# Second layer of a routed graph network: aggregation issued one tile ahead of the transform, and the means' transpose moved from TensorE to VectorE

### Which function is being tuned?

```python
def sage_conv(h, W_l, b_l, W_r):
    aggr = jax.ops.segment_sum(h[src], dst, num_segments=n) * inv_deg
    return aggr @ W_l + b_l + h @ W_r
for e in range(4):
    h = x                                    # 1250 nodes x 512
    for l in range(2):
        h = jax.nn.relu(sage_conv(h, Wl[e, l], bl[e, l], Wr[e, l]))
    expert_outs.append(h)
sel = jnp.take_along_axis(jnp.stack(expert_outs, axis=1), top_i[:, :, None], axis=1)
out = jnp.sum(sel * top_v[:, :, None], axis=1)
```

### Which lines change?

TensorE now issues `neighbours(i + 1)` and `turn_rows(i + 2)` before `transformed(i)`, with two PSUM banks for the sums. The scaled means are evicted in plain order and VectorE turns them by 16 transposes of 32 partitions x 128 columns (`turn_pieces`), each from one partition quarter to another. The own rows of tiles 0 to 2 come by one gather each and are turned in the same 16 pieces; later tiles keep four gathers and one transpose. The TensorE transposes of means and of tile 0's own rows are gone. Every expert gets at least one tile. Buffers are moved so that the third tile's counts can be gathered earlier.

```diff
             def mean(i):
                 act.wait_ge(*agg_done(i + 1))
-                a.activation(quartered(agn[:]), in_quarters(ps[:, 4, :]), ACT.Copy, scale=rec[:, i, 4:5]
-                             ).then_inc(agn_ready.sem, 1)
+                a.activation(agn[:], ps[:, 3 + i % 2, :], ACT.Copy, scale=rec[:, i, 4:5]).then_inc(agn_ready.sem, 1)
 
             def mean_high(i):
-                act.wait_ge(*agg_turned(i + 2 if i > 0 else 1))
-                copy(aggT[0], ps[:, 5, :].rearrange("p (c n) -> p c n", n=S)
-                     ).then_inc(aggT_hi_ready.sem, 1)
-
+                act.wait_ge(*agn_turned(i + 1))
+                copy(aggT[0], aT_f[:].rearrange("p (k n) -> p k n", k=KC)).then_inc(aggT_hi_ready.sem, 1)
+
+            mean(0)
+            mean_high(0)
             for i in range(NT):
-                if i > 0:
-                    turned_high(i)
+                if i == 0:
+                    turned_high(0)
+                else:
+                    turned_high(i)
                     gated(i - 1)
-                mean(i)
-                mean_high(i)
-                if i == 0:
-                    turned_high(i)
+                    mean_high(i)
+                if i + 1 < NT:
+                    mean(i + 1)
             gated(NT - 1)
...
-            def order_hidden():
-
-                dve.wait_ge(*hrow_in[0](16))
-                v.tensor_copy(quartered(hT_f[:]), in_quarters(by_row(hrow[0]))).then_inc(hrow_used.sem, 1)
+            def turn_pieces(o, rows):
+                for q in range(RQ):
+                    for r in range(RQ):
+                        last = v.transpose(by_pair(o[32 * r:32 * r + 32])[:, q],
+                                           rows[32 * q:32 * q + 32, 128 * r:128 * r + 128].rearrange("p (k a) -> p k a", k=KC))
+                return last
 
             def turn_hidden(i):
 
-                dve.wait_ge(*hrow_in[i % HB](16 * RQ * (i // HB + 1) if i % HB else 16 + 16 * RQ * (i // HB)))
-                dve.wait_ge(*heT_lo_ready(i))
-                v.transpose(by_pair(hT_f[:]), hrow[i % HB][:].rearrange("p q (k a) -> p q k a", k=KC)).then_inc(hrow_used.sem, 1)
+                dve.wait_ge(*hrow_in[i % HB](16 + 16 * RQ * (i // HB)))
+                if i > 0:
+                    dve.wait_ge(*heT_lo_ready(i))
+                if i >= HB:
+                    last = v.transpose(by_pair(hT_f[:]), hrow[i % HB][:].rearrange("p q (k a) -> p q k a", k=KC))
+                else:
+                    last = turn_pieces(hT_f, by_row(hrow[i]))
+                last.then_inc(hrow_used.sem, 1)
...
+            def turn_mean(i):
+                dve.wait_ge(*agn_ready(i + 1))
+                if i > 0:
+                    dve.wait_ge(*aggT_lo_ready(i))
+                turn_pieces(aT_f, agn).then_inc(agn_turned.sem, 1)
...
-            for i in range(NT):
-                if i > 0:
-                    biased(i - 1)
-                if i == 0:
-                    counts_low(i)
-                    mean_low(i)
-                    order_hidden()
+            counts_low(0)
+            counts_in(1)
+            counts_low(1)
+            turn_mean(0)
+            mean_low(0)
+            turn_hidden(0)
+            turned_low(0)
+            counts_in(2)
+            turn_hidden(1)
+            for i in range(1, NT):
+                biased(i - 1)
                 turned_low(i)
-                if i > 0:
-                    counts_low(i)
-                if i < NT - 1:
-                    counts_in(i + 1)
-                if i > 0:
-                    mean_low(i)
-                if i < NT - 1:
+                if i + 1 < NT:
+                    counts_low(i + 1)
+                turn_mean(i)
+                mean_low(i)
+                if i + 2 < NT:
+                    counts_in(i + 2)
+                if i + 1 < NT:
                     turn_hidden(i + 1)
             biased(NT - 1)
...
                 for j, (here, (hi, lo), w) in enumerate((own, means) if i > 0 else (means, own)):
                     pe.wait_ge(*here(i + 1))
                     for c in range(KC):
-                        if i == 0 and j == 0 and c == KC // 2:
-                            turn_hidden()
-                        if i > 0 and j == 0 and c == 1:
-                            turn_means(i)
...
+            k, he_here, w2_here = slot_of(0)
+            neighbours(0, k, he_here)
+            turn_rows(1)
             for i in range(NT):
-                k, he_here, w2_here = slot_of(i)
-                neighbours(i, k, he_here)
+                here = k, w2_here
                 if i + 1 < NT:
-                    turn_rows(i + 1)
-                if i == 0:
-                    turn_means(i)
-                transformed(i, k, w2_here)
+                    k, he_here, w2_here = slot_of(i + 1)
+                    neighbours(i + 1, k, he_here)
+                if i + 2 < NT:
+                    turn_rows(i + 2)
+                transformed(i, *here)
```

More of the change, by code:

```diff
@@ L293, in gnn_kernel @@
         assert 4 * RQ * NT <= 384 and lg_at + 768 <= lg_end and 4 * NT <= 96
-        crow = [at(f"crow_{k}", [S, N], F16, R4 + 2528 * k) for k in range(3)]
+        crow = [at(f"crow_{k}", [S, N], F16, R4 + 32 + 2528 * k) for k in range(3)]
         crow_lo = at("crow_lo", [S, N], F16, row_at - 512)
-        CTs = at("CTs", [P, T, S], F32R, 157504)
+        CTs = at("CTs", [P, T, S], F32R, 155648)
         HB = 3
-        hrow = [at(f"hrow_{k}", [128, RQ, KC * 32], F32, 162624 + 2048 * k) for k in range(HB)]
-        hT_f = at("hT_f", [128, D], F32, 162624 + 2048 * HB)
-        assert 162624 + (HB + 1) * 2048 <= R4
+        hrow = [at(f"hrow_{k}", [128, RQ, KC * 32], F32, 160768 + 2048 * k) for k in range(HB)]
+        hT_f = at("hT_f", [128, D], F32, 160768 + 2048 * HB)
+        aT_f = at("aT_f", [128, D], F32, 160768 + 2048 * (HB + 1))
+        assert 160768 + (HB + 2) * 2048 <= R4 + 32 and R4 + 32 + 3 * 2528 <= 179168
         b2_b = at("b2_b", [S, NE, D], F32, 147456)
@@ L350, in gnn_kernel @@
         hrow_in = signals("hrow_in0 hrow_in1 hrow_in2")
-        (crow_turned, cts_ready, ctl_ready, hrow_used, heT_hi_ready, heT_lo_ready, agg_done, agn_ready, agg_turned,
+        (crow_turned, cts_ready, ctl_ready, hrow_used, heT_hi_ready, heT_lo_ready, agg_done, agn_ready, agn_turned,
          aggT_hi_ready, aggT_lo_ready, tm_ready, tg_ready, settled) = signals(
-            "crow_turned cts_ready ctl_ready hrow_used heT_hi_ready heT_lo_ready agg_done agn_ready agg_turned "
+            "crow_turned cts_ready ctl_ready hrow_used heT_hi_ready heT_lo_ready agg_done agn_ready agn_turned "
             "aggT_hi_ready aggT_lo_ready tm_ready tg_ready settled")
@@ L586, in _ @@
             for s in hrow_in:
-                sp.wait_ge(*s(16 if s is hrow_in[0] else 16 * RQ))
+                sp.wait_ge(*s(16))
             load_expert(1)
@@ L720, in gather_hidden @@
             def gather_hidden(i):
-                if i == 0:
-                    gather(by_row(hrow[0]), t_d.rearrange("e p t d -> (e p t) d"), i, 1, hrow_in[0])
+                if i < HB:
+                    gather(by_row(hrow[i]), t_d.rearrange("e p t d -> (e p t) d"), i, 1, hrow_in[i])
                     return
@@ L735, in _ @@
             pool.wait_ge(*w_lo_ready(KC * (cut_number(NE - 1, 1) + 1)))
-            for i in range(2):
+            for i in range(3):
                 gather_counts(i)
@@ L742, in _ @@
             pool.wait_ge(*pre_ready(NE * T))
-            gather_counts(2)
             gather_hidden(2)
@@ L1590, in places @@
                 link(v.tensor_tensor(n_e[:], place[:, T - 1, :], total[:, T - 1, :], ALU.add))
-                link(v.tensor_scalar(nt_e[:], n_e[:], 0.0, None, ALU.is_gt))
+                link(v.memset(nt_e[:], 1.0))
                 for k in range(1, T):
@@ L1685, in turned_low @@
                 dve.wait_ge(*heT_hi_ready(i + 1))
-                whole = hT_f[:] if i > 0 else ps[:, 3, :]
-                v.scalar_tensor_tensor(heT[1], whole.rearrange("p (k n) -> p k n", k=KC), 0.0, f32(heT[0]), ALU.max, ALU.subtract
+                v.scalar_tensor_tensor(heT[1], hT_f[:].rearrange("p (k n) -> p k n", k=KC), 0.0, f32(heT[0]), ALU.max, ALU.subtract
                                        ).then_inc(heT_lo_ready.sem, 1)
-            def order_hidden():
-                dve.wait_ge(*hrow_in[0](16))
-                v.tensor_copy(quartered(hT_f[:]), in_quarters(by_row(hrow[0]))).then_inc(hrow_used.sem, 1)
-            def turn_hidden(i):
-                dve.wait_ge(*hrow_in[i % HB](16 * RQ * (i // HB + 1) if i % HB else 16 + 16 * RQ * (i // HB)))
-                dve.wait_ge(*heT_lo_ready(i))
-                v.transpose(by_pair(hT_f[:]), hrow[i % HB][:].rearrange("p q (k a) -> p q k a", k=KC)).then_inc(hrow_used.sem, 1)
+            def turn_pieces(o, rows):
[4 more added lines that the diff above has]
+                return last
+            def turn_hidden(i):
```

(33 more changed lines are left out.)

### Where does the old version spend its time?

One profiled execution on the slowest core, in us unless ns is written; L12 is line 12 of the kernel. 1 busy time (PEld: TensorE's weight loads), 2 busy tenths in 40 slices (PEclk: granted clock), 3 DMA queues, 4 the chain that ended last, 5 costly groups with the idle time before them and its releaser, 6 DMA issues.

```text
span 754.9 us, 11813 instructions
## 1 busy us (share of the span) xinstructions
PE 730.1 (97%) x3658; PEld 589.5 (78%) x3658; DVE 406.6 (54%) x1005; ACT 291.4 (39%) x582; POOL 189.6 (25%) x210
## 2 busy tenths in 40 slices
PE   5899999999999999999999999999999999999995
PEld 3599977888888887777777777778788888888883
DVE  8899889998842649524424424343343343343340
ACT  6966678776642523313313313122222222222221
POOL 4000000000000103832000100275756556455501
PEclk9999999999999999999999999999999999999998
DMA  9000001111401447799699782369846974249920
GB/s 214 28 4 3 4 3 35 34 34 52 153 3 55 130 125 250 206 362 340 200 361 309 239 316 97 117 173 290 283 91 164 305 241 83 55 96 243 333 64 7
DMA packets 46538, 115.18 MB, mean 153 GB/s; under 512 B 8436, under 2 KB 8648, under 8 KB 46457
## 3 DMA queue, kind: packets, MB, share of 16 engines
q1 hardware_dynamic: 28581, 77.60, 31.7%
q0 software_dynamic: 9232, 19.65, 11.7%
q10 hardware_dynamic: 8644, 16.86, 6.9%
HBM read 64.89 MB, written 50.08 MB: 152 GB/s over the span
## 4 chain that ended last, share of the span: by engine, by line
PE 93%; DVE 3%; ACT 1%; issue 1%; POOL 0%; DVEq 0%; ACTq 0%; POOLq 0%
PE ps L1746 16%; PE ps L1747 16%; PE ps L1748 16%; PE ps L2154 7%; PE ps L2153 6%; PE ps L1948 3%; PE ps L1942 3%; PE ps L2015 3%; PE ps L2016 3%; PE ps L1943 3%; PE ps L1823 3%; PE ps L2078 2%; PE ps L1886 1%; PE ps L2164 1%; PE ps L1888 1%; PE ps L1887 1%
## 5 line engine op out<-in xcount | busy, mean ns | idle before, releaser
L725 POOL DMA_INDIRECT hrow<-t_d,piece_i x88 | 84.6, 961 | 26.8 <-issue 26.2
L2154 PE MATMUL ps<-slots,CTs 125*128 x230 | 91.1, 396 | 0.0
L1562 DVE TENSOR_TENSOR he_t<-ps,b_b 125x512 f32<-125x512 f32 x40 | 27.6, 691 | 105.8 <-PE ps L1748 72.6
L1040 ACT ACTIVATE slots<-he_t 125x512 fp32r<-125x512 f32 x40 | 25.4, 635 | 150.9 <-DVE he_t L1562 140.2
L2153 PE MATMUL ps<-slots,CTs 125*128 x207 | 81.7, 395 | 0.0
L1655 DVE CAST CTs<-ps 125x512 fp32r<-125x512 f16 (+1 forms) x69 | 37.2, 595 | 75.3 <-PE ps L2078 75.3
L1746 PE MATMUL ps<-W,agT_hi 128*125 128x512 f32 x160 | 63.5, 397 | 0.0
L1746 PE MATMUL ps<-W,h2T_hi 128*125 128x512 f32 x160 | 63.4, 396 | 0.0
L1748 PE MATMUL ps<-W,agT_lo 128*125 128x512 f32 x160 | 63.3, 396 | 0.0
L1747 PE MATMUL ps<-W,agT_hi 128*125 128x512 f32 x160 | 63.2, 395 | 0.0
L1747 PE MATMUL ps<-W,h2T_hi 128*125 128x512 f32 x160 | 63.2, 395 | 0.0
(11 more groups left out here) (311 smaller groups left out, 1686.0 us busy)
## 6 DMA issues: line engine op xcount, KB each, us to landing
he_d<-slots SPq DMA_DIRECT2D x30, 448.0 KB
slots<-he_d SPq DMA_DIRECT2D x30, 448.0 KB
w_d<-slots SPq DMA_DIRECT2D x3, 4096.0 KB, 17.5
slots<-w_d SPq DMA_DIRECT2D x24, 512.0 KB, 22.5
t_d<-he_t SPq DMA_DIRECT2D x40, 224.0 KB
raw<-in_L_gnn_Wl ACTq DMA_DIRECT2D x4, 1024.0 KB, 8.5
raw<-in_L_gnn_Wr ACTq DMA_DIRECT2D x4, 1024.0 KB, 5.6
slots<-in_L_gnn_Wl ACTq DMA_DIRECT2D x4, 1024.0 KB, 9.1
```

The lines of the kernel that those rows point to most:

```text
L725: g.indirect_dma_start(hrow[i % HB][:, q, :], None, t_d.rearrange("e p t (r f) -> (e p t r) f", r=RQ), bass.IndirectOffsetOnAxis(ap=piece_ ...
L1040: a.activation(HE[:, t, 0:D], he_t[:, (x * T + t) % 4, :], ACT.Relu).then_inc(he_hi_ready.sem, 1)
L1562: v.tensor_tensor(in_quarters(he_t[:, n % 4, :]), in_quarters(ps[0:P, bank_of(x, g, t), :]), quartered(b1_b[:, x % 2, :]), ALU.add).then_i ...
L2154: last = mm(o, CTs[:, t, :], part(k, P, t * 1024 + D, P), start=False, stop=t == T - 1)
```

### How long did it take before?

| what | value |
|---|---|
| profiled execution, its own time | 756.64 us |
| its span in the profile | 754.9 us |
| TensorE matmul busy | 730.1 us (97%) |
| VectorE, ScalarE, GpSimd busy | 406.6, 291.4, 189.6 us |
| chain that ended last | TensorE 93%, VectorE 3%, ScalarE 1% |
| 500 to 730 us of the span: VectorE, ScalarE busy | 86.25, 53.84 us of 230 |
| starts of neighbouring 512-column matmuls in tile 0 | 0.23 us apart |
| granted TensorE clock, 300 to 730 us | full |
| last matmul of tile 0's `neighbours` starts | 485.70 us |

### Faster or slower?

New time over old: 1.0145, so slower.

The changed kernel takes 767.42 us (median of 7 runs), the kernel before 756.56 us (8 runs): ratio 1.0145, interval 1.0134 to 1.0157. The change made the kernel slower by 10.9 us. The profiled execution took 767.31 us, its span is 765.6 us against 754.9.

What follows compares the result with a forecast made beforehand. TensorE, back to back at full clock, was taken to bound the second layer: 756.6 - 9.9 (transposes removed) + 3.5 (lost at the end), about 750.3 us. Predicted 750.5 us, range 746.5 to 755.5.

Steps and rivals of the forecast that it cites:

- Taking the four transposes off TensorE is worth about 0.45 us a tile: Second layer, TensorE: removing a tile's group of four f32 transposes saves about 0.45 us, 9.9 us for 22 tiles.
- A piece takes 0.2 us, 3.4 us a tile: VectorE: each of 16 added transposes a tile takes 0.2 us, from casts' 0.14 us per instruction and 0.09 us hidden.
- The start comes out even: First tiles: TensorE waits some 3 us for tile 1's counts and tile 0's pieces, about what tile 0 loses.
- In the steady stretch nothing waits: Middle tiles: means stand about 7 us after the previous transform, needed after about 8; period falls from 11.3 to 10.8.
- The end loses 3.5 us: Last two transforms, no neighbours between: about 1.9 us bare before the own half and 1.6 before the means.
- The other side, 759 us if a piece takes 0.33 us: Means come just when needed, each of the first tiles waits, tail 5.5 us, about 759 us; chance of slower 0.11.

### Why was the prediction wrong?

The forecast was 750.5 us, faster; the kernel became slower, 767.4 us against 756.6. The main cause is the length of the 16 VectorE pieces that turn a tile's means. With the means turned by one whole transpose instead (the exchange between partition quarters left out, all else of the change kept) the kernel took 751.75 us: the pieces cost 15.7 us, about three times the 5.4 us by which that kernel beats the one before. With the own rows of the first three tiles in four gathers and whole turns, the same swap cost 8.0 us (755.12 to 763.12).

**Taking the four transposes off TensorE is worth about 0.45 us a tile: right.** In the new order, undisturbed tiles stood 11.23 us apart with TensorE's transposes and 10.79 with one VectorE transpose: 0.44 us.

**A piece takes 0.2 us, 3.4 us a tile: wrong, and this is the step that failed.** I had taken the fixed part and the cost of a column from two sizes of cast, which makes about 0.28 us for 128 columns, and let neighbouring pieces overlap by 0.09 us as three casts in a row do. (16 pieces of 0.2 us are 3.2 us, not 3.4, and the terms of the forecast add up to 750.2 us, not 750.3; neither matters here.) The length was nearly right, the overlap was not there: a piece lasts 302 ns and the next starts after 315, so a batch takes 5.04 us. Why the pieces do not overlap stays open. A whole transpose does overlap with the instruction ahead of it: with the means turned whole, one starts at 537.62 us, 0.09 us before an instruction that starts at 537.02 and lasts 0.69 ends. Each piece writes to another partition quarter than the piece before it; pieces that stay in one quarter were not tried. From 128 columns in 0.302 us and 512 in 0.702 follow 1.04 ns a column and 0.17 us fixed. A piece uses a quarter of the partitions, so 16 pieces run through 2,048 columns instead of 512 (2.1 us), and pay the fixed part 16 times (2.7 us). The Trainium skill, "VectorE: DVE Perf Modes", section "The TRN2 errata — SBUF-src ops pay a fixed extra latency per instruction", gives (N + 151) cycles at 0.96 GHz for an f32 tensor_tensor of N columns. Used for a transpose of 128 columns that is an estimate of 0.29 us; the trace, with 0.302 us, nearly agrees. The Trainium skill, "VectorE: DVE Perf Modes", section "Rules for kernel authors", says that chained operations are not to be fused for speed but their number is to be kept small. The pieces bear that out with the 2.7 us of their fixed parts.

**The start comes out even: wrong.** The forecast had some 3 us of waits against what tile 0 saves. The start lost 9.8 us. VectorE did one 5.04 us batch after another for the means and own rows of the first tiles; behind them TensorE stood idle 1.61, 3.17, 0.54 and 2.78 us, after 0.66 us that the profile puts down to no engine. The forecast had no term for the clock: behind the 3.17 and the 2.78 us of idle the granted clock fell to its lower level, 1.2 GHz, and 21 matmuls took 4.2 us more than at 2.4 GHz. The 8.8 us of idle and the 4.2 us, less tile 0's old wait of 1.6 us and four groups of TensorE transposes (1.8 us), make 9.6 of the 9.8 us. With the means turned whole the start was 8.3 us shorter.

**In the steady stretch nothing waits: nearly right in the waits, wrong in the gain.** The means arrived 0.3 us before TensorE asked, no wait is listed in those tiles but for gathered counts and, in the 22nd tile, 0.31 us for the means, and the period fell only from 11.33 to 11.02 us, not to 10.8. The pieces give back 0.23 us a tile, since with the whole turn the distance was 10.79; why they do is not shown. Three late gathers of counts, which the order needs one transform earlier, took another 2.5 us from three tiles (distances of 11.45, 12.08 and 11.99 us). So 19 tiles gained 3.2 us where 0.45 us each would have been 8.6.

**The end loses 3.5 us: right in kind, too small.** It lost 4.6 us. The waits before the last transform's two halves were 1.70 and 3.18 us; with the means turned whole the second went and the last tile took 7.55 us instead of 10.98.

**The other side, 759 us if a piece takes 0.33 us: the right mechanism, priced too low.** The pieces came out at 0.315 us and the time at 767.4. That sum kept the full 9.9 us of gain, put the end at 5.5 us and so left about 6.8 us for the start (759 less 756.6 - 9.9 + 5.5). The start lost 9.8 us, with a lower clock that no term covered, and the steady tiles gained 3.2 us.

The order, with the means turned on TensorE as before and all own rows in four gathers, took 761.94 us, 4.8 us more than the kernel before. That is a second cost, of the order and of tile 0's four gathers together, but not the main one: in the same order and gathers, one whole transpose gave 755.12 us, below the 757.12 of the kernel before beside it, and 16 pieces 763.12. Within this cost a wait of 4.6 us for a count gather stands out. With one gather for each of the first three tiles, the load of the second expert was issued 9 us earlier and the wait was 2.26 us; an earlier gather of these counts was not tried.

### What carries over to other kernels?

Cost a split transpose by its columns and its instructions: a piece on 32 partitions costs a full instruction, and the time of the batch is pieces x (fixed part + columns), without overlap, until a trace shows otherwise. A stage moved to an idle engine is free only where other work covers its latency; look at the first and the last tiles, where the pipeline is not full, before counting the steady gain. When work is pulled one step ahead, list what feeds it, gathers too, and check that they are issued a step earlier.

### What did the runs show of the hardware?

- VectorE's 32x128 f32 transposes, each to another partition quarter than the last, follow each other every 315 ns with a duration of 302 ns, while casts of 125x512 that last 682 to 686 ns overlap: three (two of 512 columns, one of 256) end within 1.61 us. Whole 128x512 transposes overlap with the instruction ahead of them by 0.09 us.
- After 3.17 us of idle TensorE ran 13 matmuls of 512 columns at 0.43 us each instead of 0.23, with a granted clock of 0.50. In the kernel before, its idle time around tile 0 (at most 1.6 us at a stretch) brought no fall. The last idle stretch alone does not tell: after the 3.18 us in the last tile the changed kernel kept the full clock (1.00 from 754 to 758 us), while after the same 3.18 us the kernel with four gathers and pieces for the means had 0.60 (748 to 752 us).
- An indirect gather of counts landed in 3.5 to 4.2 us at a DMA share of 0.4 to 0.65, in 4.0 to 5.7 us at 0.76 to 0.89, and in 6.8 to 12.2 us at 1.0 and above, while an expert's rows and weights were loading (share over the 4 us after its issue; between 0.9 and 1.0 both occur). The kernel before has such gathers too (10.3 us for the one issued at 506.72 us) and no wait for them; with the counts needed one transform earlier they held TensorE for up to 5.4 us.
